# First layer of a two-layer image kernel: statistics moved into the transforms, row loads put ahead, zeroing shared with GpSimd, feature sums taken by VectorE

## The chip, the core and the metric

One core of a Trainium2 chip runs the whole program. The metric is the device time of one execution in microseconds (us). The kernel before takes 17788.97 us, the median of three runs (17787.79 to 17808.69).

Engines are called as in the profile: PE (TensorE), DVE (VectorE), ACT (ScalarE), POOL (GpSimd), SP (the queue that issues the DMAs).

## The reference, cut to what matters

Two layers follow each other on `x` of shape (8, 64, 192, 192), all float32. The change touches the first layer only. Per image the first layer does:

```
h  = group_norm(x)                                   # statistics of the image itself
xf = rfft2(h)[:32, :32]                              # 32 x 32 modes, by matrix products
xf = mix2(gelu(mix1(xf)))                            # small complex channel mixes
h  = irfft2(xf) + h + x                              # back to 192 x 192
f  = gelu(fe_w @ group_norm(h) + fe_b)               # "feats", 64 channels per pixel
gf = mean of f over all pixels                       # feeds a small gate network
gate, four experts out of 16 = top_k(gate_network(gf))
out = h + sum of 2 shared gelu(w @ f + b) / 2 + sum of 4 chosen gelu(w @ f + b) * gate
```

The second layer is a state space scan (Mamba) over all 294912 tokens, a projection, a layer norm and a residual. It reads the first layer's output from `u_dram` and starts when the first layer is through.

## The kernel before, in words

`layer0` handles the eight images one after the other. An image lies in `big` (128 partitions: 64 channels by 2 halves of the height; 18432 columns), loaded by `load_x` (L307 to L312) as nine tiles of 2048 columns, two DMAs of 512 KB each. The same image is also loaded a second time in another layout for the transforms, by `load_rows` (L302 to L305): eight chunks of 8 channels, two DMAs of 576 KB each, into five buffers, of which two are tiles of their own (`xh`) and three lie in `arena`, where the features of the image before are kept until the convolutions have read them.

The stages of an image are:

- **First transform** (PE L380): per chunk 64 recorded matmuls into two of four PSUM banks. ACT copies one half of a chunk's result out (L542), DVE the other half (L653), into `y_w` in `arena`. PE waits for the copy of chunk i-2 before it overwrites the bank for chunk i.
- **Statistics** (DVE L639, `bn_stats`): 48 instructions of 384 columns over `big`, 18 of them (`STAT_EARLY`) run ahead, in the convolutions of the image before, from use 84 (`STAT_AT`) on, one after each accumulation; the other 30 run between the copies of the first transform. `bn_aggr` (L667) and a chain of small steps make the scale of the group norm from them.
- **Second transform** (PE L389), which ACT copies out with the scale (L550, L551), after 8 of its 32 modes PE needs the mean (L396). Then the two mixes (PE L405, L406, L416; DVE adds the bias, L689).
- **Zeroing** (ACT L556): `z_rows`, 12288 columns of `arena`, is set to zero, since the next step writes half of each row only. Then the way back along the height (PE L431, copied out by ACT L561 and DVE L696) and along the width (PE L441; DVE L702 adds it to `big`; ACT L570 sums the squares).
- **Features** (PE L464, ACT L577): 18 pairs of 2 x 512 pixels, gelu into `feats` in `arena`, with the sum over the pair taken by the same ACT instruction (`accum_out`, shown as a separate ACTIVATION_READ_ACCUMULATOR row). DVE adds the 18 sums (L723); PE uses them at L472 after the matmuls of use 1.
- **Convolutions**: 108 uses, 36 for two shared convolutions, then 72 for four experts in six groups of 3 pairs x 4 experts. PE L512, ACT gelu L599, DVE accumulates into `big` (L780). POOL builds the experts' weights (L819 to L823).

SP issues all DMAs in one written order. In the convolutions of image b, after the last use of each pair it stores that pair of `big` to `u_dram` (L331), and loads the rows of image b+1 into a part of `arena` as soon as that part is free (pairs 10, 13 and 16). After each group of three pairs it waits for the stores of the group before and loads the x tiles of image b+1 that fit into the stored columns. The tiles 7 and 8 (of 0 to 8) come after the last store. Only then does it go to the row chunks 5 to 7, whose buffers the first chunks free.

DVE waits for the x tiles by two semaphores: `x_loaded[0]` for tiles 0 to 3 (`X_FIRST = 4`), `x_loaded[1]` for the rest. The two waits are these:

```
if i == 2:
    dve.wait_ge(x_loaded[1], b * (32 * X_LOADS[1]) + 32 * X_LOADS[1])
...
if not last and use >= STAT_AT:
    if done == 0:
        dve.wait_ge(x_loaded[0], b * (32 * X_LOADS[0]) + 64 * X_LOADS[0])
```

Of the kernel before, what the change touches and what calls it, by code (L numbers as in the profile page):

```python
# [8 lines left out]
ALU = mybir.AluOpType  # L9
ACT = mybir.ActivationFunctionType  # L10
# [14 lines left out]
PAD = 3  # L25
# [52 lines left out]
IMG_C = 64  # L78
# [30 lines left out]
N_XLOAD = COLS // XLOAD  # L109
X_FIRST = 4  # L110
STAT_EARLY = 18
STAT_AT = 84
STAT_FIRST = X_FIRST * XLOAD // ROW2
# [4 lines left out]
def layer0(nc, semaphores, d, x, u_dram):  # L118
# [6 lines left out]
    with ExitStack() as ctx:  # L125
# [3 lines left out]
        def sem(name):  # L129
            return semaphores.enter_context(nc.semaphore("f_" + name))  # L130
# [98 lines left out]
        x_loaded = [sem(f"x_loaded{i}") for i in range(2)]  # L229
        X_LOADS = (X_FIRST, N_XLOAD - X_FIRST)  # L230
        u_stored = [sem(f"u_stored{i}") for i in range(2)]
        pad_stored = sem("pad_stored")
        a1_ready, a1_act, a1_dve = sem("a1_ready"), sem("a1_act"), sem("a1_dve")
# [37 lines left out]
        def _(sp):  # L271
# [44 lines left out]
            def image(b, last):  # L316
                for i in range(ROW_BUFS, N_CHC):
                    sp.wait_ge(a1_ready, b * (2 * N_CHC) + 2 * (i - ROW_BUFS + 1))
                    load_rows(b, i)
                if not last:  # L320
                    sp.wait_ge(a1_ready, b * (2 * N_CHC) + 2 * (ROW_BUFS + 1))
                    load_rows(b + 1, 0)
                    sp.wait_ge(conv_done, b * TOP_K + TOP_K)
                    load_rows(b + 1, 1)
                loaded = 0
                for g in range(PAIRS // ROUND):
                    for k in range(ROUND):
                        p = g * ROUND + k
                        wait_summed(sp, b, max(u for u in range(USES) if USE[u][0] == p))
                        for hh in range(2):  # L330
                            sp.dma_start(u_dram[:, bass.ds(b * (2 * COLS) + (PAD + hh * COLS + p * 2 * PIX), 2 * PIX)],  # L331
                                         big[hh * IMG_C:(hh + 1) * IMG_C, p * 2 * PIX:(p + 1) * 2 * PIX]).then_inc(u_stored[g % 2], 16)
                        if not last and p in rows_free:
                            load_rows(b + 1, rows_free[p])
                    if not last and g > 0:
                        sp.wait_ge(u_stored[(g - 1) % 2], b * (PAIRS * 16) + (g - 1) // 2 * (ROUND * 32) + ROUND * 32)
                        while (loaded + 1) * XLOAD <= g * ROUND * 2 * PIX:
                            load_x(b + 1, loaded)
                            loaded += 1
                if not last:  # L340
                    sp.wait_ge(u_stored[1], b * (PAIRS * 16) + PAIRS * 16)
                    while loaded < N_XLOAD:
                        load_x(b + 1, loaded)
                        loaded += 1

            sp.wait_ge(w_ready, 1)
            sp.dma_start(u_dram[:, 0:PAD], st[0:IMG_C, 0, 0:PAD]).then_inc(pad_stored, 16)
            for i in range(ROW_BUFS):
                load_rows(0, i)
            for i in range(N_XLOAD):  # L350
                load_x(0, i)
# [3 lines left out]
            for i in range(2):  # L355
                sp.wait_ge(u_stored[i], PAIRS * 16 * B)
            sp.wait_ge(pad_stored, 16)

# [167 lines left out]
        def _(act):  # L526
# [12 lines left out]
            def image(b):  # L539
# [12 lines left out]
                for k in range(2):  # L552
                    act.wait_ge(l1_ready, b * 2 + k + 1)
                    act.activation(o1[:, k * 512:(k + 1) * 512], ps[2 + k][:, :], ACT.Gelu, bias=mix1_bias[:, :]).then_inc(o1_done, 1)

                act.activation(arena[:, 0:IMG_H * IMG_C], ones[:, 0:1].to_broadcast([128, IMG_H * IMG_C]), ACT.Copy,  # L556
                               scale=0.0).then_inc(zero_done, 1)
                act.wait_ge(zero_done, b + 1)
                for i in range(IMG_C // 4):
# [14 lines left out]
                for p in range(PAIRS):  # L574
                    act.wait_ge(fe_ready, b * PAIRS + p + 1)
                    at = 4 + 2 * (p % 2)
                    act.activation(feats[:, 2 * p * PIX:2 * (p + 1) * PIX], ps_all[:, at:at + 2, :].rearrange("p t x -> p (t x)"), ACT.Gelu,  # L577
                                   bias=fe_bias[:, :], accum_out=fsum[:, p:p + 1]).then_inc(fe_done, 1)
                def gate_activation(i):
# [29 lines left out]
        def _(dve):  # L609
# [30 lines left out]

            def image(b, last):
                own = [0]
# [6 lines left out]

                done = STAT_EARLY  # L650
                for i in range(N_CHC):
                    dve.wait_ge(a1_ready, b * (2 * N_CHC) + 2 * i + 2)
                    dve.tensor_copy(y_w[:, 1, :, :, i * CHC:(i + 1) * CHC].rearrange("p y r c -> p c r y"),  # L653
                                    ps[2 * (i % 2) + 1][0:HALF, :].rearrange("p (c r y) -> p c r y", c=CHC, r=2)).then_inc(a1_dve, 1)
                    if i == 2:
                        dve.wait_ge(x_loaded[1], b * (32 * X_LOADS[1]) + 32 * X_LOADS[1])

                    upto = STAT_EARLY + (STAT_FIRST - STAT_EARLY) * (i + 1) // 2 if i < 2 else \
                        STAT_FIRST + (N_ROW2 - STAT_FIRST) * (i - 1) // (N_CHC - 2)
                    while done < upto:  # L660
                        statistics(done)
                        done += 1

                dve.wait_ge(bn_done, b * N_ROW2 + N_ROW2)
# [20 lines left out]
                for i in range(8):  # L685
# [6 lines left out]
                    ins.then_inc(o2_done, 1)  # L692
                dve.wait_ge(zero_done, b + 1)
                for i in range(IMG_C // 4):
# [26 lines left out]

                dve.wait_ge(fe_done, b * PAIRS + PAIRS)
                dve.tensor_reduce(ftot[:, :], fsum[:, :], AX.X, ALU.add).then_inc(ftot_done, 1)  # L723
# [47 lines left out]
                gate_step = {"attend": attend, "spread": spread, "rank": rank, "weigh": weigh, "normalise": normalise, "pick": choose}  # L771
                done = 0
                for use, (p, e) in enumerate(USE):
# [21 lines left out]
            dve.wait_ge(x_loaded[0], 32 * X_LOADS[0])  # L795
            for i in range(STAT_EARLY):
                statistics(i)
            with dve.Fori(0, B - 1) as b:
                image(b, False)
            image(B - 1, True)  # L800

        @block.gpsimd
        def _(pool):
            lo, hi = slice(0, 64), slice(64, 128)

            def image(b):
                own = [0]

                def step(ins):
# [723 lines left out]
```

## Time and profile before

| what | value |
|---|---|
| median of 3 runs | 17788.97 us |
| profiled execution, device time | 17798.74 us |
| its span, first to last instruction | 17797.0 us |
| mean granted TensorE clock | 0.943 |
| busy: PE, DVE, ACT, POOL | 86%, 92%, 65%, 84% |
| first layer, from the start to its last accumulation | about 2955 us |
| one image of the first layer, from the first statistics ahead in one image to those of the next | about 358 us |

A busy share is a mean over two layers with different limits: the first layer is the first sixth of the span, in which POOL does almost nothing, and the rest is the scan, with DVE and POOL busy throughout. A timeline row reads: start, time taken, engine, line, operation, output<-inputs, count of merged instructions, and in brackets the idle time of that engine ahead of the row and what ended it.

### The profile page before, as it was taken

How to read it: one execution, taken by the hardware profiler on the slowest of the kernel's cores; microseconds unless marked ns; L12 is line 12 of the kernel's file. 1: busy time of each engine (PE TensorE's matmuls, PEld its weight loads, DVE VectorE, ACT ScalarE, POOL GpSimd, SP SyncE). 2: the span in 40 equal slices, each digit the busy share in tenths (PEclk: the TensorE clock that was granted, in tenths of full speed). 3: DMA queues.
4: the chain of work that ended last, by engine and by line, in shares of the span. 5: the costliest groups of instructions: out<-in, count | busy, mean ns of one | idle time of the engine just before them, and what ended most of it. 6: DMA issues, size and time to landing. Idle time of an engine off the chain costs nothing. (4 is left out here: it accounts for less than half of the span.)

```text
span 17797.0 us, 270849 instructions
## 1 busy us (share of the span) xinstructions
PE 15385.0 (86%) x77068; PEld 5387.7 (30%) x77068; DVE 16325.8 (92%) x10849; ACT 11495.0 (65%) x12325; POOL 14901.1 (84%) x6820
## 2 busy tenths in 40 slices
PE   7888787888888888888888888888888888888888
PEld 4554453222222222222222222222222222222222
DVE  5556656999999999999999999999999999999999
ACT  4466556666666666666666666666666666666666
POOL 0000002999999999999999999999999999999999
PEclk9888888999999999999999999999999999999999
DMA  3322332777777777777777777777777777777776
GB/s 88 90 65 66 96 94 78 236 238 239 238 238 239 237 238 237 239 238 236 240 238 236 240 237 238 241 237 238 238 238 239 236 239 239 236 240 238 238 240 219
DMA packets 1188450, 3743.82 MB, mean 210 GB/s; under 512 B 156768, under 2 KB 257232, under 8 KB 1178960
## 3 DMA queue, kind: packets, MB, share of 16 engines
q1 hardware_dynamic: 1188176, 3740.25, 65.9%
q8 instruction: 162, 2.65, 0.1%
q14 instruction: 112, 0.92, 0.0%
HBM read 3550.89 MB, written 188.74 MB: 210 GB/s over the span
## 5 line engine op out<-in xcount | busy, mean ns | idle before, releaser
L1405 POOL TENSOR_TENSOR m_hc<-m_h,m_hc 128x1024 f32<-128x1024 f32 x4608 | 10821.0, 2401 | 12.4 <-DVE m_h L1385 10.8
L1385 DVE TENSOR_TENSOR_SCAN m_h<-m_decay,m_h,m_slots 128x1024 f32<-128x1024 f32 x3168 | 7262.8, 2329 | 0.1
L1120 PE MATMUL m_y_ps<-m_hc,m_ident 64*64 64x512 f32 x36864 | 4691.6, 625 | 2.1 <-POOL m_hc L1405 2.1
L1322 ACT ACTIVATE m_decay<-m_delta,m_a_neg 128x1024 f32<-128x1024 f32 x3168 | 3500.5, 1140 | 627.1 <-DVE m_h L1385 591.2
L1369 DVE TENSOR_TENSOR m_slots<-m_du,m_slots 128x1024 f32<-128x1024 f32 x3168 | 3740.4, 1213 | 158.3 <-PE m_slots L1112 154.0
L1414 POOL TENSOR_TENSOR m_bsb<-m_du,m_bsb 128x1024 f32<-128x1024 f32 x1440 | 3484.8, 2420 | 162.6 <-DVE m_du L1396 162.1
L1112 PE MATMUL m_slots<-m_parts,m_sel 96*128 96x512 bf16 x6336 | 2074.2, 412 | 1521.7 <-DVE m_h L1385 1480.1
L1385 DVE TENSOR_TENSOR_SCAN m_h<-m_slots,m_h,m_bsb 128x1024 f32<-128x1024 f32 x1440 | 3343.8, 2322 | 0.0
L1317 ACT ACTIVATE m_slots<-m_delta,m_a_neg 128x1024 f32<-128x1024 f32 x1440 | 1607.4, 1116 | 2562.0 <-DVE m_h L1385 2562.0
L819 POOL TENSOR_TENSOR f_xh<-f_exp_w,f_pick 128x1024 f32<-128x1024 f32 x32 | 60.9, 1904 | 2691.9 <-DVE f_conv_b L769 2690.0
L1120 PEld LDWEIGHTS m_y_ps<-m_hc,m_ident 64*64 64x64 f32 x36864 | 1203.2, 135 | 2587.4 <-issue 2587.3
L1112 PEld LDWEIGHTS m_slots<-m_parts,m_sel 96*128 96x128 bf16 x6336 | 388.8, 98 | 4231.7 <-DVE m_h L1385 3599.8
L512 PE MATMUL f_ps<-f_arena,f_conv_w 64*64 64x512 f32 x6912 | 987.5, 650 | 336.3 <-DVE f_big L780 239.1
L599 ACT ACTIVATE f_ps<-f_ps,f_conv_b 128x1024 f32<-128x1024 f32 x864 | 931.7, 1088 | 391.2 <-PE f_ps L512 362.4
L1263 ACT ACTIVATE m_delta<-m_proj 128x1024 f32<-128x1024 f32 x288 | 295.0, 1024 | 805.6 <-PE m_proj L1165 805.6
L780 DVE SCALAR_TENSOR_TENSOR f_big<-f_ps,f_gate,f_big 128x1024 f32<-128x1024 f32 x576 | 710.9, 1276 | 52.0 <-ACT f_ps L599 47.6
L1222 ACT ACT_TABLE_LOAD x581 | 745.4, 1283 | 14.9 <-DVE m_w_skip L1361 4.6
L1139 PE MATMUL m_proj<-m_u,m_w_convA 128*128 128x512 f32 x1152 | 649.1, 645 | 119.5 <-DVE m_du L1396 103.2
L1161 PE MATMUL m_proj<-m_e_plus,m_ident 128*128 128x512 f32 x1152 | 685.1, 680 | 7.0 <-ACT m_e_plus L1259 7.0
L1242 ACT ACTIVATE m_e_abs<-m_proj,m_dt_b 128x1024 f32<-128x1024 f32 x288 | 321.0, 1115 | 526.6 <-PE m_proj L1155 526.6
L1162 PE MATMUL m_proj<-m_e_abs,m_ident 128*128 128x512 f32 x1152 | 624.8, 625 | 0.0
L1164 PE MATMUL m_proj<-m_du,m_ident 128*128 128x512 f32 x1152 | 624.0, 625 | 0.0
(229 smaller groups left out, 17318.0 us busy)
## 6 DMA issues: line engine op xcount, KB each, us to landing
m_hc<-c_scratch SPq DMA_DIRECT2D x4608, 512.0 KB, 5.8
m_bsb<-b_scratch SPq DMA_DIRECT2D x1440, 512.0 KB, 4.7
m_u<-u_scratch SPq DMA_DIRECT2D x288, 256.8 KB, 4.0
m_u<-u_scratch SPq DMA_DIRECT2D x288, 256.5 KB, 3.6
f_big<-in_x_dram SPq DMA_DIRECT2D x144, 512.0 KB, 9.6
u_scratch<-f_big SPq DMA_DIRECT2D x288, 256.0 KB, 3.8
m_ures<-u_scratch SPq DMA_DIRECT2D x576, 128.0 KB, 4.5
out_dram<-m_ost SPq DMA_DIRECT2D x576, 128.0 KB, 2.3
```

Of the source, the lines that this page charges most:

```text
L512: mm = pe.matmul(ps[2 * (use % SLOTS) + t][hh * IMG_C:(hh + 1) * IMG_C, :], conv_w[rows, e, rows], feats[rows, (2 * p + hh) * PIX:(2 * p + ...
L599: act.activation(v, v, ACT.Gelu, bias=conv_b[:, e:e + 1]).then_inc(g_done, 1)
L780: dve.scalar_tensor_tensor(h, ps_all[:, at:at + 2, :].rearrange("p t x -> p (t x)"), 1 / SHARED if e < SHARED else gate[:, e - SHARED:e - ...
L1112: mm = pe.matmul(slots[:, n % 2, j * TOK:(j + 1) * TOK], sel[:, j * NS + n, :], parts[q][:, :], start=True, stop=True)
L1120: mm = pe.matmul(y_ps[j * C:(j + 1) * C, r, :], ident[r * C:(r + 1) * C, r * C:(r + 1) * C], hc[r * C:(r + 1) * C, n % RING, j * TOK:(j + ...
L1222: act.preload_act_table_set(name)
L1317: act.activation(slots[:, n % 2, :], delta[q][:, :, :].rearrange("p j t -> p (j t)"), ACT.Exp, scale=a_neg[:, n:n + 1]).then_inc(expy_done, 1)
L1322: act.activation(decay[:, n % A_RING, :], delta[q][:, :, :].rearrange("p j t -> p (j t)"), ACT.Exp, scale=a_neg[:, n:n + 1]).then_inc(exp_ ...
L1369: dve.tensor_tensor(slots[:, n % 2, :], du[q][:, :, :].rearrange("p j t -> p (j t)"), slots[:, n % 2, :], ALU.mult).then_inc(dbu_done, 1)
L1385: dve.tensor_tensor_scan(h[:, n, :], a, b, h[:, n, MAC - 1:MAC], ALU.mult, ALU.add).then_inc(scan_done, 1)
L1405: pool.tensor_tensor(hc[:, n % RING, :], h[:, n, :], hc[:, n % RING, :], ALU.mult).then_inc(hc_done, 1)
L1414: pool.tensor_tensor(b, du[q][:, :, :].rearrange("p j t -> p (j t)"), b, ALU.mult).then_inc(dbuy_done, 1)
```

## The change

Five things are changed, in the first layer alone.

- `X_FIRST` is 7: `x_loaded[0]` now counts seven x tiles. The statistics ahead (`STAT_EARLY`, `STAT_AT`) are gone. DVE waits for all seven tiles before the first copy of the first transform, does 7 `bn_stats` after each of the copies 0 to 4 and 2 after copy 5, and after copy 7 waits for the last two tiles and does the remaining 11.
- SP loads x tiles 7 and 8 of an image in that image's first transform, behind the row chunks 5 and 6, and no longer at the end of the convolutions of the image before.
- ACT zeroes columns 8192 to 12287; POOL zeroes 0 to 8191 when the second transform is done.
- The features' ACT instruction has no `accum_out`; DVE sums each pair with a `tensor_reduce` over 1024 columns.
- DVE's loop runs over all eight images, where the last one had its own copy of the code.

```diff
-X_FIRST = 4
-STAT_EARLY = 18
-STAT_AT = 84
+X_FIRST = 7
+ZERO_SPLIT = 8192
+X_LATE = N_XLOAD - X_FIRST
...
                 for i in range(ROW_BUFS, N_CHC):
                     sp.wait_ge(a1_ready, b * (2 * N_CHC) + 2 * (i - ROW_BUFS + 1))
                     load_rows(b, i)
+                    if i == ROW_BUFS:
+                        sp.wait_ge(u_stored[1], b * (PAIRS * 16) + 16)
+                    if i - ROW_BUFS < X_LATE:
+                        load_x(b, X_FIRST + i - ROW_BUFS)
...
                 if not last:
-                    sp.wait_ge(u_stored[1], b * (PAIRS * 16) + PAIRS * 16)
-                    while loaded < N_XLOAD:
-                        load_x(b + 1, loaded)
-                        loaded += 1
+                    assert loaded == X_FIRST, loaded
...
-                act.activation(arena[:, 0:IMG_H * IMG_C], ones[:, 0:1].to_broadcast([128, IMG_H * IMG_C]), ACT.Copy,
+                act.activation(arena[:, ZERO_SPLIT:IMG_H * IMG_C], ones[:, 0:1].to_broadcast([128, IMG_H * IMG_C - ZERO_SPLIT]), ACT.Copy,
                                scale=0.0).then_inc(zero_done, 1)
-                act.wait_ge(zero_done, b + 1)
+                act.wait_ge(zero_done, b * 2 + 2)
...
-                                   bias=fe_bias[:, :], accum_out=fsum[:, p:p + 1]).then_inc(fe_done, 1)
+                                   bias=fe_bias[:, :]).then_inc(fe_done, 1)
...
-                done = STAT_EARLY
+                done = 0
+                dve.wait_ge(x_loaded[0], b * (32 * X_LOADS[0]) + 32 * X_LOADS[0])
                 for i in range(N_CHC):
                     dve.wait_ge(a1_ready, b * (2 * N_CHC) + 2 * i + 2)
...
-                    if i == 2:
-                        dve.wait_ge(x_loaded[1], b * (32 * X_LOADS[1]) + 32 * X_LOADS[1])
...
+                    while done < min(STAT_FIRST, (i + 1) * 7):
                         statistics(done)
                         done += 1
+                dve.wait_ge(x_loaded[1], b * (32 * X_LOADS[1]) + 32 * X_LOADS[1])
+                while done < N_ROW2:
+                    statistics(done)
+                    done += 1
...
-                dve.wait_ge(fe_done, b * PAIRS + PAIRS)
+                for p in range(PAIRS):
+                    dve.wait_ge(fe_done, b * PAIRS + p + 1)
+                    dve.tensor_reduce(fsum[:, p:p + 1], feats[:, 2 * p * PIX:2 * (p + 1) * PIX], AX.X, ALU.add).then_inc(fsum_done, 1)
+                dve.wait_ge(fsum_done, b * PAIRS + PAIRS)
...
-                    if not last and use >= STAT_AT:
-                        if done == 0:
-                            dve.wait_ge(x_loaded[0], b * (32 * X_LOADS[0]) + 64 * X_LOADS[0])
-                        if done < STAT_EARLY:
-                            statistics(done)
-                            done += 1
-                assert last or done == STAT_EARLY, done
-
-            dve.wait_ge(x_loaded[0], 32 * X_LOADS[0])
-            for i in range(STAT_EARLY):
-                statistics(i)
-            with dve.Fori(0, B - 1) as b:
-                image(b, False)
-            image(B - 1, True)
+
+            with dve.Fori(0, B) as b:
+                image(b)
...
             def image(b):
                 own = [0]
+                pool.wait_ge(a2_ready, b * 4 + 4)
+
+                pool.tensor_tensor(arena[:, 0:1], ones[:, 0:1], ones[:, 0:1], ALU.subtract).then_inc(zero_first, 1)
+                pool.memset(arena[:, 1:ZERO_SPLIT], 0.0).then_inc(zero_done, 1)
```

The store of the padding ahead of the first image now counts on `u_stored[1]`, and SP waits for it once before the first x tile; the counts of the other waits on that semaphore are moved by 16. With `X_FIRST` at 7 the loop over the groups loads the seven tiles at the same places as before.

## Rows read from the trace of the kernel before

**Rows 1.** The span in 40 equal slices, POOL's busy tenths.

```profile
POOL 0000002999999999999999999999999999999999
```

**Rows 2.** Timeline of DVE, end of the convolutions of the first image.

```profile
362.44 33.27 DVE L780 SCALAR_TENSOR_TENSOR f_big<-f_ps,f_gate,f_big 128x1024 f32<-128x1024 f32 x27 [0.17 <-ACT f_ps L599]
410.49 0.56 DVE L639 BATCH_NORM_STATS2 f_st<-f_big 128x6 f32<-128x384 f32 x1 [14.78 <-DMA f_big<-in_x_dram]
...
439.08 7.35 DVE L780 SCALAR_TENSOR_TENSOR f_big<-f_ps,f_gate,f_big 128x1024 f32<-128x1024 f32 x6
```

**Rows 3.** View of line 639, first layer: idle before it, us and times.

```profile
  DMA f_big<-in_x_dram: 225.1, 16
```

**Rows 4.** Timeline of SP's DMA issues, same convolutions.

```profile
399.40 1.70 SPq L312 DMA_DIRECT2D f_big<-in_x_dram  x2
425.66 2.82 SPq L331 DMA_DIRECT2D u_scratch<-f_big  x4
```

**Rows 5.** Timeline of DVE, first transform of the second image.

```profile
471.81 1.94 DVE L639 BATCH_NORM_STATS2 f_st<-f_big 128x6 f32<-128x384 f32 x4 [10.11 <-DMA f_big<-in_x_dram]
...
508.95 2.36 DVE L639 BATCH_NORM_STATS2 f_st<-f_big 128x6 f32<-128x384 f32 x5
511.36 1.45 DVE L667 BATCH_NORM_AGGREGATE f_mv<-f_st 128x2 f32<-128x288 f32 x1
```

**Rows 6.** Timeline of PE, the same first transform and the second.

```profile
444.10 11.09 PE L380 MATMUL f_ps<-f_dft_h,f_xh 96*96 96x64 f32 x128
...
477.07 20.74 PE L380 MATMUL f_ps<-f_dft_h,f_xh 96*96 96x64 f32 x128 [5.56 <-DMA f_xh<-in_x_dram]
...
509.24 7.06 PE L389 MATMUL f_ps<-f_dft_w,f_arena 96*128 96x64 f32 x32 [1.19 <-DVE f_arena L653]
```

**Rows 7.** Stretches: width, PE or all engines busy, PEclk, DMA share, GB/s.

```profile
452.00:462.00 10.00, 10.00 (x120) 1.00 1.06 273
...
482.00:500.00 18.00, 18.00 (x114) 0.50 0.46 103
...
75.00:80.00 5.00, 0.00 (x0) 0.00 (x0) 0.82 (x2) 0.00 (x0) 0.00 (x0) 1.00 1.02 229
```

**Rows 8.** Timeline of all engines, first transform of the first image.

```profile
79.18 8.38 DVE L639 BATCH_NORM_STATS2 f_st<-f_big 128x6 f32<-128x384 f32 x18 [43.32 <-DMA f_big<-in_x_dram]
87.47 0.99 DVE L653 COPY f_arena<-f_ps 96x512 f32<-96x512 f32 x1
...
88.52 25.86 PE L380 MATMUL f_ps<-f_dft_h,f_arena 96*96 96x64 f32 x160 [22.58 <-DVE f_arena L653]
```

**Rows 9.** Timelines of ACT and PE, second image, around the zeroing.

```profile
545.51 10.43 ACT L556 ACTIVATE f_arena<-f_ones 128x12288 f32<-128x12288 f32 x1
...
553.90 2.86 PE L431 MATMUL f_ps<-f_idft_h,f_arena 64*128 64x192 f32 x16 [1.34 <-DVE f_arena L689]
557.01 8.03 PE L431 MATMUL f_ps<-f_idft_h,f_arena 64*128 64x192 f32 x48 [0.25 <-DVE f_arena L696]
566.70 0.92 PE L441 MATMUL f_ps<-f_idft_w,f_arena 128*128 128x192 f32 x4 [1.65 <-ACT f_arena L561]
```

**Rows 10.** Timelines of PE and ACT, second image, features and gate.

```profile
612.59 2.19 PE L464 MATMUL f_ps<-f_big,f_fe_s 64*64 64x512 f32 x16 [0.31 <-ACT f_arena L577]
...
634.01 0.59 PE L472 MATMUL f_ps<-f_ftot,f_g_w 128*128 128x1 f32 x2
...
628.72 1.11 ACT L577 ACTIVATE f_arena<-f_ps,f_fe_bias 128x1024 f32<-128x1024 f32 x1 [0.19 <-PE f_ps L464]
629.73 0.19 ACT L577 ACTIVATION_READ_ACCUMULATOR f_arena<-f_ps,f_fe_bias 128x1 f32 x1
```

**Rows 11.** Costliest groups of the page: busy, mean ns, idle before.

```profile
L1405 POOL TENSOR_TENSOR m_hc<-m_h,m_hc 128x1024 f32<-128x1024 f32 x4608 | 10821.0, 2401 | 12.4 <-DVE m_h L1385 10.8
L1385 DVE TENSOR_TENSOR_SCAN m_h<-m_decay,m_h,m_slots 128x1024 f32<-128x1024 f32 x3168 | 7262.8, 2329 | 0.1
...
L819 POOL TENSOR_TENSOR f_xh<-f_exp_w,f_pick 128x1024 f32<-128x1024 f32 x32 | 60.9, 1904 | 2691.9 <-DVE f_conv_b L769 2690.0
```

More of the change, by code:

```diff
@@ L230, in layer0 @@
         X_LOADS = (X_FIRST, N_XLOAD - X_FIRST)
+        fsum_done = sem("fsum_done")
+        zero_first = sem("zero_first")
         u_stored = [sem(f"u_stored{i}") for i in range(2)]
-        pad_stored = sem("pad_stored")
         a1_ready, a1_act, a1_dve = sem("a1_ready"), sem("a1_act"), sem("a1_dve")
@@ L335, in image @@
                     if not last and g > 0:
-                        sp.wait_ge(u_stored[(g - 1) % 2], b * (PAIRS * 16) + (g - 1) // 2 * (ROUND * 32) + ROUND * 32)
+                        sp.wait_ge(u_stored[(g - 1) % 2], b * (PAIRS * 16) + (g - 1) // 2 * (ROUND * 32) + ROUND * 32 + (g - 1) % 2 * 16)
                         while (loaded + 1) * XLOAD <= g * ROUND * 2 * PIX:
@@ L340, in image @@
                 if not last:
-                    sp.wait_ge(u_stored[1], b * (PAIRS * 16) + PAIRS * 16)
-                    while loaded < N_XLOAD:
-                        load_x(b + 1, loaded)
-                        loaded += 1
+                    assert loaded == X_FIRST, loaded
             sp.wait_ge(w_ready, 1)
-            sp.dma_start(u_dram[:, 0:PAD], st[0:IMG_C, 0, 0:PAD]).then_inc(pad_stored, 16)
+            sp.dma_start(u_dram[:, 0:PAD], st[0:IMG_C, 0, 0:PAD]).then_inc(u_stored[1], 16)
             for i in range(ROW_BUFS):
                 load_rows(0, i)
-            for i in range(N_XLOAD):
+            sp.wait_ge(u_stored[1], 16)
+            for i in range(X_FIRST):
                 load_x(0, i)
@@ L355, in _ @@
             for i in range(2):
-                sp.wait_ge(u_stored[i], PAIRS * 16 * B)
-            sp.wait_ge(pad_stored, 16)
+                sp.wait_ge(u_stored[i], PAIRS * 16 * B + i * 16)
         @block.tensor
@@ L639, in statistics, with image @@
                 dve.bn_stats(st[:, i, :], big[:, i * ROW2:(i + 1) * ROW2]).then_inc(bn_done, 1)
-            def image(b, last):
+            def image(b):
                 own = [0]
@@ L654, in image @@
                                     ps[2 * (i % 2) + 1][0:HALF, :].rearrange("p (c r y) -> p c r y", c=CHC, r=2)).then_inc(a1_dve, 1)
-                    if i == 2:
-                        dve.wait_ge(x_loaded[1], b * (32 * X_LOADS[1]) + 32 * X_LOADS[1])
-                    upto = STAT_EARLY + (STAT_FIRST - STAT_EARLY) * (i + 1) // 2 if i < 2 else \
-                        STAT_FIRST + (N_ROW2 - STAT_FIRST) * (i - 1) // (N_CHC - 2)
-                    while done < upto:
+                    while done < min(STAT_FIRST, (i + 1) * 7):
                         statistics(done)
                         done += 1
+                dve.wait_ge(x_loaded[1], b * (32 * X_LOADS[1]) + 32 * X_LOADS[1])
+                while done < N_ROW2:
+                    statistics(done)
+                    done += 1
                 dve.wait_ge(bn_done, b * N_ROW2 + N_ROW2)
@@ L692, in image @@
                     ins.then_inc(o2_done, 1)
-                dve.wait_ge(zero_done, b + 1)
+                dve.wait_ge(zero_done, b * 2 + 2)
                 for i in range(IMG_C // 4):
@@ L771, in image @@
                 gate_step = {"attend": attend, "spread": spread, "rank": rank, "weigh": weigh, "normalise": normalise, "pick": choose}
-                done = 0
                 for use, (p, e) in enumerate(USE):
```

## The prediction

> **What bounds the kernel now.** I read the slices of the span first: POOL is idle in the first six slices and busy in all later ones [rows 1]. The first layer, which alone is changed, is those six slices and a part of the seventh. Its eight images repeat with a period of about 358 us, so what one image gains counts seven or eight times, and the whole is a small part of 17.8 ms. Then I looked for idle time of DVE in one image. In the convolutions it accumulates 27 uses in 33.27 us, 1.232 us each, up to 395.71 (362.44 + 33.27), and then stands still for 14.78 us until x tiles land; after that each use is followed by a `bn_stats`, and the last use ends at 446.43 (439.08 + 7.35) [rows 2]. The view of the statistics' line says that such waits for tiles sum to 225.1 us over 16 occurrences [rows 3]. The second one per image stands in the first transform, 10.11 us [rows 5]. PE at the same place waits 5.56 us for rows, and its pace halves: 128 matmuls (two chunks) take 11.09 us ahead of the wait and 20.74 behind it [rows 6]. The granted clock in the stretches shows why: 1.00 (2.4 GHz) at 452 to 462, 0.50 (1.2 GHz) at 482 to 500, with PE busy without a gap in both [rows 7]. So the stage is set by three things in turn: the transfers of x, DVE's waits for them, and PE's clock after an idle.
>
> **Convolutions.** Statistics and wait leave them. After use 84 (ending at 395.71) 23 uses remain: 23 x 1.232 = 28.3 us, ending at 424.0 and not 446.4. That takes 22.4 us off this stage, in seven images (the last one has no next). PE's first transform then begins at 444.10 - 22.4 = 421.7.
>
> **What is late next.** DVE now waits for seven tiles ahead of its first copy. Queued behind this wait are all eight copies of the first transform, and PE waits for the first of them in the middle of chunk 2. I work out when tile 6 lands. The order of the transfers is the old one up to it: six pair stores, two row chunks, tiles 4 to 6. Before, from the issue of the first of these stores (425.66 [rows 4]) to the landing of tile 8 (471.81 [rows 5]) 46.15 us pass. Tiles 7 and 8 are now behind it: one tile is 1.05 MB, at 229 GB/s (a stretch of x loads alone [rows 7]) 4.58 us, so 46.15 - 9.16 = 37.0 us. The first store is issued after use 93, 9 x 1.232 us behind use 84, at 406.8. Tile 3, issued at 399.40 as before [rows 4], lands at 410.49 [rows 2], so the queue isn't free at 406.8. Starting at 406.8 the tiles are there at 443.8; starting only when tile 3 has landed, at 447.5. I take 445.0, nearer the lower end, since a part of the 37.0 is the way from an issue to its transfer, which now runs beside tile 3.
>
> **PE behind it.** Chunks 0 and 1 take 11.09 us and the first half of chunk 2 another 2.8, up to 435.6. PE goes on 1.05 us after DVE begins its first copy (87.47 to 88.52 [rows 8]), at 446.05. It has then been idle for 10.4 us, longer than the 5.56 us behind which the clock was found at 0.50. So I count the remaining five and a half chunks at the slow pace, 10.37 us each (20.74 / 2): 57.0 us, and 1.19 us for the last copy: the second transform begins at 504.3, where it began at 509.24 [rows 6]. Of the 22.4 us **4.9 us** remain per image, 7 x 4.9 = 34.5 us. The rest becomes a wait of PE for DVE for tile 6.
>
> **Statistics and row loads.** While DVE works off 7 `bn_stats` at a time (8.38 / 18 = 0.47 us each [rows 8], 3.3 us in a chunk of 10.4) PE hides them. After the last copy 11 are left and not 5: 11 x 0.47 = 5.1 us for 2.36 us, 2.8 us more. PE needs the mean 7.06 us into the second transform, at 516.3; the aggregate ended at 512.8 (511.36 + 1.45 [rows 5]). So 3.5 us of slack become 0.7, and it costs nothing as long as PE is slow; at the full clock it would cost about 3 us per image. On SP the row chunk 5 goes ahead of tiles 7 and 8. It is moved past nothing that is wanted earlier: it comes at 445 + 5, tile 7 and 8 and chunks 6 and 7 behind it at some 5 us each, done at about 470, and PE wants chunk 5 at 446 + 26 = 472. The 5.56 us wait [rows 6] goes. SP's new wait for the last stores stands behind chunk 5 and ahead of tiles that nobody needs before 503. Cost: nothing, by PE's slow pace; at full pace chunk 5 would be asked for at 460, still after 450.
>
> **First image.** DVE started its 18 statistics at 79.18 and its first copy at 87.47 [rows 8]. Now it waits for three more tiles: 79.18 + 3 x 4.58 = 92.9. PE goes on 5.4 us later and is paced by itself behind that (160 matmuls in 25.86 us, the slow pace): **+5.4 us**, once.
>
> **Zeroing.** ACT's 12288 columns take 10.43 us from 545.51 and end at 555.94, while PE is ready at 553.90; it then fills four banks and goes on at 557.01 [rows 9]. ACT's third takes a third, 3.6 us (4096 x 0.85 ns and 0.1). PE then is last: 2.86 + 8.03 = 10.89 us from 553.90 is 564.8, and a copy of 0.8 us brings the next step to about 565.8 and not 566.70: **0.9 us**, in seven images (the first I leave out): 6.3 us. For POOL's 8192 columns the trace of before shows no row. The bounds: ACT's own zeroing, 0.85 ns a column, 7.0 us; POOL's slowest two-operand row, 2401 / 1024 = 2.34 ns, 19.2 us [rows 11]. I take the POOL row of this layer, 1904 / 1024 = 1.86 ns, 15.2 us. It starts at the end of the second transform, 509.24 + 4 x 7.1 = 537.6, and is done at 552.8, ahead of the first copy at 554.6; the mixes on PE, ACT and DVE cover it. At 19.2 us it would be 2.2 us late, and the change would lose 1.3 us here per image.
>
> **Feature sums.** ACT's row ends at 629.83, its accumulator read at 629.92 [rows 10]: 0.09 us saved where PE waits for ACT, once in two pairs (2.19 busy and 0.31 idle, 2.50 us). Nine times 0.09 is 0.8 us; the bounds are 0 (the read is not what PE waits for) and 9 x 0.31 = 2.8 us (the whole wait goes). I take **0.9 us**, in eight images 7.2 us. DVE, idle in this stage, gets 18 sums over 1024 columns. Its price by `bn_stats` is 0.47 x 1024 / 384 = 1.24 us, the upper end is the slowest DVE row with 1024 columns, the scan, 2.33 us [rows 11]; I take 1.24, a reading operation over one tensor in SBUF being nearest. 18 x 1.24 = 22.3 us fit beside 22.5 us of features, and the last ends 1.4 us behind ACT's 629.9, where PE wants the total at 634.0 [rows 10].
>
> **Sum.** -34.5 - 6.3 - 7.2 + 5.4 = -42.6 us. The profiled execution took 17798.74 us (span 17797.0 and 1.74 around it): 17756.1. The median of the runs is lower by a factor of 0.99945: **17746 us**.
>
> **Rivals.** *The clock comes back.* PE would get through the first transform at the pace of 452 to 462. For it: that stretch held 1.00 with the same matmuls. Against it: at 482 to 500 PE was just as busy and stayed at 0.50 [rows 7]. Price: 5.5 chunks at 5.55 us, 30.5 for 57.0, and the second transform in 14.2 for 28.4, less 3 us for the late mean: 37.7 us more per image, 264 in seven, 17482 us. The Trainium skill, page "TensorE: Matmul & The Clock Gate", section "What's actually happening", speaks for this case: "the default state is throttled, and activity releases the throttle." By that rule a PE with work in hand would be released soon after 446; the trace doesn't agree for these matmuls, with 0.50 over 18 us of uninterrupted work.
>
> *The wait only moves.* If the transfers run slower beside convolutions that no longer pause (the 14.78 us pause gave the queue time to empty), tile 6 lands later, at 7 us of total per us. At 451.1 nothing is left: about 17789 us. For it: DMA is the resource that both waits had in common. Against it: the 46.15 us that I scale were measured on a full queue.
>
> *Slower: DVE's sums.* This is decided at the point where PE asks for the total: 18 sums from the first finished pair (about 608) to 634.0 may take 1.42 us each. Beyond that each 0.1 us costs 1.8 us in each of eight images. At the scan's 2.33 us it is 16.4 us an image, 131 in all, 17877 us; the gain is eaten at 1.72 us. Against it: only the scan of all DVE rows with 1024 columns is that slow, the accumulation takes 1.23 us with two operands [rows 2].
>
> **How the numbers follow.** Forecast 0.68, clock 0.05, wait only moved 0.18, slower 0.09. The forecast's own range is 17715 to 17785: 7 x (-1.2 to +2.5) us for tile 6, -15 to +7 for the features, +15 if POOL takes 19 us, and the runs' own spread of 21. The range over the cases is 17695 to 17805; it leaves out the clock's case, most of the slower one and a tail. Faster or slower by over 0.2% (35.6 us, about what a measurement of this kernel tells from no change) begins at 17753 and 17825. The forecast lies only 7 us beyond the first, so 0.18 of its 0.68 go to no change: faster 0.50 + 0.05, no change 0.18 + 0.18, slower 0.09.
>
> **What would show it.** Right: no idle of DVE for tiles in the convolutions; the accumulations 1.23 us apart to the end; one wait of DVE for tiles ahead of the first copy, ending some 21 us behind the last accumulation; PE idle for about 10 us in chunk 2, PEclk 0.50 from there to the mixes; POOL's zeroing over before PE's way back begins; sums of 1.2 us on DVE; a period of about 351 us. Wrong: a granted clock of 1.00 behind that wait, tile 6 past 450, or PE waiting for the total behind use 1.

## The result, and the profile after

The changed kernel takes 17731.74 us (median of 6 runs, 17724.31 to 17741.13), the kernel before 17788.38 us on the same chip: a ratio of 0.9966, interval 0.9955 to 0.9976, so 57 us faster. The prediction was 17746 us. The profiled execution took 17741.13 us, the longest of the six, with a span of 17739.3 us. In it the first layer ends 69.0 us earlier than in the profile of before, and the second layer, which the change does not touch, is 11.4 us longer; over all the profiles of this study the second layer lies between 14841 and 14854 us, so that is its spread.

Summed over the eight images, the first layer's stages changed by these amounts (from the begin of each stage's first instruction to the begin of the next stage's; the smaller ones, together -3.5 us, left out):

| stage | us | per image |
|---|---|---|
| convolutions | -159.8 | -20.8 to -25.4 in seven (mean -22.7), -0.8 in the last |
| first transform, up to DVE's first copy | +121.3 | +7.1 in the first, +14.6 to +17.9 in seven (mean 16.3) |
| way back along the height | -14.5 | -1.0 in five, -8.0 in two, +6.6 in one |
| way back along the width | -8.0 | -3.2 to +0.4 |
| features | -4.5 | -1.2 to +0.2 |

The timeline of DVE in the kernel after, around the end of the first image's convolutions and the second image's first transform (start, width, engine, line, operation, out<-in, shapes, count; in brackets the idle time before it and what ended it):

```profile
379.61 40.97 DVE L784 SCALAR_TENSOR_TENSOR f_big<-f_ps,f_gate,f_big 128x1024 f32<-128x1024 f32 x33
440.94 1.01 DVE L656 COPY f_arena<-f_ps 96x512 f32<-96x512 f32 x1 [20.37 <-DMA f_big<-in_x_dram]
...
499.49 5.12 DVE L641 BATCH_NORM_STATS2 f_st<-f_big 128x6 f32<-128x384 f32 x11
504.65 1.45 DVE L669 BATCH_NORM_AGGREGATE f_mv<-f_st 128x2 f32<-128x288 f32 x1
```

Where [rows 2] had a wait of 14.78 us and statistics between the uses, the accumulations now run through, 40.97 / 33 = 1.24 us each, to 420.58. DVE then stands for 20.37 us. Nearly all that the convolutions gave is spent there. PE at the same place, in its timeline:

```profile
418.12 5.91 PE L382 MATMUL f_ps<-f_dft_h,f_xh 96*96 96x64 f32 x67
426.17 8.71 PE L382 MATMUL f_ps<-f_dft_h,f_xh 96*96 96x64 f32 x61 [2.14 <-issue]
434.67 5.33 PE L382 MATMUL f_ps<-f_dft_h,f_arena 96*96 96x64 f32 x32
442.00 25.86 PE L382 MATMUL f_ps<-f_dft_h,f_arena 96*96 96x64 f32 x160 [2.01 <-DVE f_arena L656]
...
499.78 7.06 PE L391 MATMUL f_ps<-f_dft_w,f_arena 96*128 96x64 f32 x32 [1.19 <-DVE f_arena L656]
```

and in stretches of the same kernel (stretch, width, busy time of PE, PEld, DVE, ACT, POOL with counts, PEclk, DMA share, GB/s):

```profile
418.00:427.00 9.00, 6.85 (x81) 6.60 (x77) 2.54 (x3) 1.09 (x1) 0.00 (x0) 1.00 0.99 264
427.00:442.00 15.00, 13.00 (x86) 12.81 (x85) 1.06 (x2) 4.20 (x4) 0.00 (x0) 0.52 1.08 251
442.00:468.00 26.00, 26.00 (x163) 26.00 (x163) 15.45 (x32) 2.08 (x2) 0.00 (x0) 0.50 0.87 182
```

This is not what the prediction saw. PE waits for DVE's copy 2.01 us and not 10.4, because it has been at the slow pace since about 427.7, ahead of that wait: 61 matmuls take 8.71 us, where 67 took 5.91. What came before the fall is a gap of 2.14 us that ends with "issue": no semaphore that the profile shows was waited for. It stands behind the 67th recorded matmul of the transform in every image but the first (1.6 to 2.1 us). In [rows 6] the same 128 matmuls ran through in 11.09 us.

### The profile page after: what moved, and what is told of

It is laid out like the page before. It is cut to its first block, busy times and chain, and to the rows that moved or that the text cites. A ratio compares the mean times of both kernels' runs of the same rounds, so it can differ in the third digit from the quotient of the medians.

```text
span 17739.3 us, 271240 instructions
## 1 busy us (share of the span) xinstructions
PE 15459.7 (87%) x77068; PEld 5503.3 (31%) x77068; DVE 16524.6 (93%) x10993; ACT 11422.1 (64%) x12181; POOL 14968.8 (84%) x6836
## 4 chain that ended last, share of the span: by engine, by line
POOL 29%; issue 23%; DMA 10%; DVE 10%; PE 6%; ACT 3%; SPq 3%; POOLq 0%; DVEq 0%; ACTq 0%
POOL m_hc L1402 18%; DMA m_hc<-c_scratch 10%; POOL m_bsb L1411 8%; DVE m_h L1382 8%; PE m_slots L1109 1%; ACT m_slots L1314 1%; POOL m_pc L1416 1%; POOL m_ost L1421 1%; SPq L1083 1%; PE m_y_ps L1117 1%; PE m_proj L1158 1%; DVE m_slots L1366 1%; PE m_proj L1159 1%; ACT m_decay L1319 1%; PE m_proj L1161 1%
## 5 line engine op out<-in xcount | busy, mean ns | idle before, releaser
L1117 PE MATMUL m_y_ps<-m_hc,m_ident 64*64 64x512 f32 x36864 | 4628.7, 616 | 98.1 <-POOL m_hc L1402 88.6
L1411 POOL TENSOR_TENSOR m_bsb<-m_du,m_bsb 128x1024 f32<-128x1024 f32 x1440 | 3551.4, 2466 | 162.9 <-DVE m_du L1393 161.9
L1158 PE MATMUL m_proj<-m_e_plus,m_ident 128*128 128x512 f32 x1152 | 758.6, 747 | 7.0 <-ACT m_e_plus L1256 7.0
L1219 ACT ACT_TABLE_LOAD x581 | 745.4, 1283 | 15.2 <-DVE m_w_skip L1358 4.6
```

The costliest lines, as they stand in the source:

```text
L1117: mm = pe.matmul(y_ps[j * C:(j + 1) * C, r, :], ident[r * C:(r + 1) * C, r * C:(r + 1) * C], hc[r * C:(r + 1) * C, n % RING, j * TOK:(j + ...
L1158: pe.matmul(proj[:, j, :], ident[:, :], e_plus[:, j, :], start=True, stop=False)
L1411: pool.tensor_tensor(b, du[q][:, :, :].rearrange("p j t -> p (j t)"), b, ALU.mult).then_inc(dbuy_done, 1)
```

## The experiments

**The three parts alone.** e1 and e2 are the kernel before with one part each, e3 is the kernel after with the two other parts taken back.

```diff
# e1_zero_only: before with
-    act.activation(arena[:, 0:IMG_H * IMG_C], ...
+    act.activation(arena[:, ZERO_SPLIT:IMG_H * IMG_C], ...
+    pool.memset(arena[:, 1:ZERO_SPLIT], 0.0).then_inc(zero_done, 1)
# e2_sums_only: before with
-    ..., accum_out=fsum[:, p:p + 1]).then_inc(fe_done, 1)
+    dve.tensor_reduce(fsum[:, p:p + 1], feats[...], AX.X, ALU.add)
# e3_stats_only: after without either
```

> The kernel before with the zeroing alone split between ACT and POOL. If the edits add up independently, the way back along the height loses about 1.0 us in each of the images in which PE runs at 2.4 GHz there (12.8 to 11.8 us in the two profiles), so -6 to -8 us in all, and the last and first image, where that step took 19.8 us at half the clock before, either stay (-7 us in sum) or come down to 11.8 us as in the changed kernel (-23 us in sum). Rival: the zeroing was hidden beside DVE's bias adds, then 0 us.

> The kernel before with the feature sums alone moved from ACT to DVE. If the accumulator read was on the path between PE and ACT: 0.1 us per two pairs, 0.9 us per image, -5 to -9 us in all. Rival, the read was not on the path, PE sets the pace: 0 us. Rival, DVE's 18 sums end after PE asks for the total: slower by some us per image, which the changed kernel's profile speaks against (sums 1.2 us each, done 4 us ahead of use).

> The changed kernel with the zeroing all on ACT and the feature sums on ACT again, so the moved statistics and loads alone. If the move gives what is left after the other two: -40 to -50 us against the kernel before. If the gain of the changed kernel comes mostly from the other two edits, by the phases of the clock: -20 us or less.

Measured: e1 17762.11 us, ratio 0.9988 (0.9979 to 0.9997), -25 us; e2 17773.15, 0.9993 (0.9984 to 1.0002), -14 and not resolved; e3 17749.47, 0.9979 (0.9970 to 0.9988), -38; before, shared by them, 17787.44. The statistics carry most of the gain. The three add up to -77 and not to the -57 of the whole change; a likely part of the difference is the slow way back shown below, which before's profile has twice and neither e1's nor e3's has, so that it counts in both. e2's features stage is 6.9 us shorter over the eight images. Of e1's profile 33 us are in the two ways back. Six images give 1.0 us on the height, as worked out; the rest is the clock. The way back along the height, in the first image of before and then of e1:

```profile
189.81 18.82 PE L431 MATMUL f_ps<-f_idft_h,f_arena 64*128 64x192 f32 x64 [1.34 <-DVE f_arena L689]
```

```profile
192.02 10.66 PE L433 MATMUL f_ps<-f_idft_h,f_arena 64*128 64x192 f32 x64 [1.32 <-DVE f_arena L691]
203.79 0.92 PE L443 MATMUL f_ps<-f_idft_w,f_arena 128*128 128x192 f32 x4 [1.10 <-ACT f_arena L563]
```

The same 64 matmuls take 18.82 us at a granted clock of 0.50 and 10.66 at 1.00. The idle time ahead of them is the same, and the second image of before had 1.34 us there as well and kept its clock [rows 9]. This slow step comes in two images of before's profile, one of after's, none of e1's or e3's, three of e4's. One such step is 7 to 8 us, so it may also be a part of the runs' spread. e3, with the old zeroing, was free of it too, so that the new zeroing prevents it is not shown.

**e4: the wait for the tiles later.** The kernel after, with DVE's wait for the seven tiles moved behind its copy of chunk 3.

```diff
-    dve.wait_ge(x_loaded[0], b * (32 * X_LOADS[0]) + 32 * X_LOADS[0])
     for i in range(N_CHC):
...
-        while done < min(STAT_FIRST, (i + 1) * 7):
+        if i == 3:
+            dve.wait_ge(x_loaded[0], b * (32 * X_LOADS[0]) + 32 * X_LOADS[0])
+        while done < min(STAT_FIRST, max(i - 2, 0) * 10):
```

> The changed kernel, but DVE waits for the seven x tiles only after its copy of chunk 3 and then does 10 statistics per copy. Theory: the wait ahead of the first copy stops PE in chunk 2, PE falls to half the clock and stays there; without the stop PE runs chunks 0 to 4 at 5.5 us each and meets the rows of chunk 5 as they land. Then the second transform begins 20 to 27 us earlier per image, and the first image gains 20 to 25 us: -160 to -280 us against the changed kernel, the larger end if the clock also holds through the second transform. Rival: the transfers alone set the end of the first transform and the half pace is hidden behind them: within 20 us of the changed kernel. Rival: the clock falls in the transforms in any case, with or without a stop: -60 to -160 us.

Measured: 17704.83 us, 0.9951 (0.9937 to 0.9965), -83 us. PE's timeline in e4:

```profile
397.49 5.91 PE L382 MATMUL f_ps<-f_dft_h,f_xh 96*96 96x64 f32 x67
405.26 10.02 PE L382 MATMUL f_ps<-f_dft_h,f_xh 96*96 96x64 f32 x61 [1.86 <-issue]
415.07 30.93 PE L382 MATMUL f_ps<-f_dft_h,f_arena 96*96 96x64 f32 x192
```

DVE's wait is gone and nothing stops PE, yet it is at 161 ns a matmul from the gap on. So DVE's wait is not what halves the clock here; the theory that it is falls. In the profiles its first layer is 22.9 us shorter than that of the kernel after: 20.4 of it in the first image, whose transform no longer waits for the tiles; the first transforms of the other seven gain some 2 us each, which two more slow ways back (above) take up.

**e5, e6, e8, e9: give PE heavy work.** Matmuls of 128x512 into the idle bank ps[6], which nothing reads: e5 has 12 in the kernel after at the wait in chunk 2; e6 has 5 in e4 ahead of chunk 2; e8 is e6 with 12 more spread over the first transform and 4 ahead of the second; e9 is e6 in the first image too, with 2 ahead of the second transform.

```diff
# e6_later_busy: e4 with
     for i in range(N_CHC):
...
+        if i == 2 and not first:
+            for _ in range(5):
+                pe.matmul(ps[6][:, :], group_avg[:, :], exp_w[:, 0:8, :], start=True, stop=True)
         for a in range(2):
```

> The changed kernel with 12 matmuls of 128x512 (group_avg by eight experts' weights into the idle bank ps[6]; nothing reads them) ahead of TensorE's wait for DVE's copy in chunk 2, from the second image on. Theory A (the transforms keep the level of the clock that they find, a short idle stretch costs it, heavy matmuls bring it back): some four of the twelve at 1.9 us, the rest at about 0.86 us, some 14.5 us, of which 2 lie beside the wait; then 5.5 chunks at 5.65 us and not 10.34 (-25.8), the second transform about 13 us shorter; -26 us per image, about -180 us on the changed kernel, about 17550 us. Rival B (the transforms cannot hold the full clock here): half pace comes back once the twelve are done, +12.5 us per image, about 17820 us. Rival C (the clock holds, but the rows from HBM are now late): between the two, with TensorE waiting for a DMA of f_xh or f_arena.

> The kernel with DVE's later wait (e4_wait_later) and 5 matmuls of 128x512 that nothing reads ahead of chunk 2 of the first transform, some 10 us behind the issue gap at which the clock fell; from the second image on. Theory A: they cost 9 us, 6 chunks gain 4.7 us each (-28) and the second transform 13: -32 us per image, about 17480 us. Rival B: +9 us per image, about 17770 us. Rival C: the rows from HBM are late at full pace, TensorE waits for a DMA, and the clock falls again there: between -15 and +5 us per image, 17600 to 17740 us.

> e6_later_busy with one more such matmul behind each half of a chunk from chunk 2 on (12), and 4 ahead of the second transform. Theory A as it stands (the level holds without them): they only cost 12 x 0.86 + 4 x 0.86 = 13.8 us per image, so about 95 us slower than e6_later_busy. Rival B (without heavy matmuls among them the transforms lose the clock): the clock holds here and not in e6_later_busy: 9 + 14 us of cost against 28 + 13 gained, about -18 us per image on e4_wait_later, about 17575 us, and faster than e6_later_busy. If not even these hold the clock: 9 + 16 x 1.9 = 40 us per image slower, about 17985 us.

> e6_later_busy with its five matmuls in the first image too, and two more of 128x512 that nothing reads ahead of the waits before the second transform. The first image runs its six last chunks at full pace (-28 us, +9 for the five): about -20 us. Theory A' (the second transform starts at the full clock where the idle 1.19 us before it is filled, and loses it some 5 us later, as in e8_later_busy_more): -2 to -5 us per image: about 17510 us. Rival: two do not hold the clock over that stretch, and only the first image gains: about 17535 us.

Measured, with before at 17785.24 (e9: 17794.67): e5 17616.66 us, 0.9901 (0.9885 to 0.9918); **e6 17555.77 us, 0.9876 (0.9860 to 0.9893)**; e8 17575.65, 0.9881 (0.9865 to 0.9898); e9 17574.39, 0.9874 (0.9857 to 0.9890). Stretches and PE's timeline of e6:

```profile
404.00:415.00 11.00, 10.61 (x62) 10.26 (x63) 1.58 (x2) 3.35 (x3) 0.00 (x0) 0.50 1.08 276
415.00:420.00 5.00, 5.00 (x10) 2.12 (x9) 0.46 (x1) 0.00 (x0) 0.00 (x0) 0.78 1.07 209
435.00:440.00 5.00, 5.00 (x62) 5.00 (x60) 5.00 (x11) 0.76 (x1) 0.00 (x0) 1.00 1.03 206
```

```profile
414.21 5.99 PE L373 MATMUL f_ps<-f_exp_w,f_group_avg 128*128 128x512 f32 x10
420.03 16.45 PE L385 MATMUL f_ps<-f_dft_h,f_arena 96*96 96x64 f32 x192
436.32 11.04 PE L385 MATMUL f_ps<-f_dft_h,f_xh 96*96 96x64 f32 x128
448.73 8.25 PE L385 MATMUL f_ps<-f_dft_h,f_arena 96*96 96x64 f32 x64 [1.36 <-DMA f_arena<-in_x_dram]
458.17 7.06 PE L394 MATMUL f_ps<-f_dft_w,f_arena 96*128 96x64 f32 x32 [1.19 <-DVE f_arena L658]
```

The five matmuls (ten records) bring the clock back within 5.99 us, and the transform then runs 320 matmuls at 86 ns, up to the next idle stretch, 1.36 us, behind which PEclk is 0.50 again (the last 64 take 8.25 us). Four of the seven later images have such a wait for rows (1.36 to 5.03 us); the three others hold 1.00 to the end of the first transform. So e6 comes 76 us short of what theory A said, and e5, whose first transform held 1.00 from the twelve matmuls to its end, 67: the second transform gains almost nothing (0.4 us at most), with 1.19 us of idle time ahead of it and 0.50 behind. e8 and e9 show that filling this does not pay. e8 is 20 us behind e6, where theory A said 95; its second transform gave back 4.5 to 5.3 us in each of the seven images. In e8 the second transform began at 1.00 and fell at about 472.4, some 5 us into it, without any idle time that the trace shows; in e9 the two matmuls took 3.45 us, and the second transform gained 0.8 to 4.2. The first image gained nothing in e9 either: faster chunks only met the rows of chunk 5 earlier, with a wait of 18.75 us. e6 beats both kernels, by 229 us against before.

**e7: is the idle time the cause?** The kernel before, in which PE also waits, between the two halves of chunk 1, for ScalarE's copy of the first.

```diff
+    if i == 1 and a == 1 and not first:
+        pe.wait_ge(a1_act, b * N_CHC + 2)
```

> The kernel before, with one wait added: from the second image on TensorE waits in chunk 1, between its two halves, for ScalarE's copy of the first half, which leaves it idle for some 1.5 to 2 us. Theory A (a short idle stretch inside the transform costs the full clock): the granted clock falls there and not at the wait for the rows of chunk 5; 3.5 chunks are 4.7 us longer each (+16), of which the row wait of 5.6 us takes up its own length: +11 to +13 us per image, about 17870 us. Rival D (the idle stretch is not what costs the clock): the clock stays at 1.00 up to the row wait, which hides the 2 us: within 10 us of the kernel before.

Measured: 17873.42 us, 1.0048 (1.0032 to 1.0065), +88 us. Timeline of PE and stretches in e7:

```profile
434.95 8.37 PE L382 MATMUL f_ps<-f_dft_h,f_xh 96*96 96x64 f32 x96
444.59 4.11 PE L382 MATMUL f_ps<-f_dft_h,f_xh 96*96 96x64 f32 x32 [1.27 <-ACT f_arena L544]
448.49 30.93 PE L382 MATMUL f_ps<-f_dft_h,f_arena 96*96 96x64 f32 x192
```

```profile
440.00:445.00 5.00, 3.73 (x45) 3.59 (x43) 1.42 (x2) 3.17 (x3) 0.00 (x0) 1.00 0.94 227
445.00:450.00 5.00, 5.00 (x40) 5.00 (x40) 1.26 (x2) 0.00 (x0) 0.00 (x0) 0.61 1.11 303
460.00:470.00 10.00, 10.00 (x65) 10.00 (x65) 2.73 (x6) 1.03 (x1) 0.00 (x0) 0.50 1.07 217
```

An idle time of 1.27 us, and nothing else new, took the clock from 1.00 to 0.50 about 1.5 us after PE went on: the 192 matmuls that took 16.48 us in before's trace take 30.93. The seven images have such waits of 1.11 to 1.74 us, and in each the clock fell; from the first to the second transform they are 9.7 to 11.7 us longer than in before's trace, 75.6 us in all. The medians' 88 is 12.6 us an image.

**e10, e11: why there is a gap.** Around its 67th matmul PE gets a packet of instructions (queue 8, 16 KB). By the queue's view, in half-microsecond stretches, it starts 5.4 to 5.9 us behind the start of the second image's transform in the kernel after, 4.5 to 5.0 in e4, but 2.4 to 2.9 in before. Over the seven later images it is 4.7 to 5.5 us in the kernel after and in e4, each with the gap, and 1.8 to 3.5 in before, without it but for 0.37 us in one image. SP issues tiles 4 and 5 7.3 us ahead of that start in e4 (390.18) and 11.9 us ahead of it in before (432.23). Both experiments load tile 5 with tile 6; e10 is built on e4 and moves DVE's wait on to chunk 5, e11 is the kernel after and nothing else.

```diff
# e11_after_tile: after with (e10_tile_later: e4 with)
     while (loaded + 1) * XLOAD <= g * ROUND * 2 * PIX:
-        load_x(b + 1, loaded)
+        if loaded != 5:
+            load_x(b + 1, loaded)
         loaded += 1
+        if loaded == 7:
+            load_x(b + 1, 5)
```

> e4_wait_later with tile 5 of the rows for the statistics loaded with tile 6, some 19 us later (1.05 MB less in the DMA queues ahead of the first transform), DVE's wait for the tiles moved on from chunk 3 to chunk 5 with 13 statistics per copy so that it costs nothing. Theory F (the issue gap of TensorE behind the 67th matmul is an instruction fetch that comes late behind the loads): the packet of queue 8 lands at 2 to 3 us behind the transform's start and not at 4.5 to 5.5, the gap goes, the granted clock holds 1.00 up to the next wait for a DMA: 8 to 26 us per image, 17520 to 17650 us. Rival G (the gap belongs to TensorE's own stream of instructions, which it now runs through faster, and not to the loads): gap of 1 to 2.1 us as in e4_wait_later, half pace from there, within 15 us of 17705 us.

> The changed kernel with one edit: tile 5 is loaded with tile 6, not with tile 4. Theory F (a late instruction fetch behind the loads makes the issue gap): no gap, chunks 0 and 1 at full pace; TensorE then stands at chunk 2 until DVE, which waits for the last of the seven tiles, has copied chunk 0: idle some 11 to 15 us, the clock falls in that idle time. If the changed kernel's first transform is set by the landing of the tiles and not by the gap, as the prediction has it, it is not faster: the tiles land 0 to 4.5 us later, 17730 to 17765 us. Rival H (the clock lost at the gap did cost the changed kernel time): faster than it, under 17715 us.

Measured: e10 17626.83 us, 0.9905 (0.9888 to 0.9921); e11 17752.62, 0.9979 (0.9969 to 0.9988). In e10 the packet starts 1.0 to 1.5 us behind the transform's start, and PE in e10:

```profile
401.01 11.09 PE L385 MATMUL f_ps<-f_dft_h,f_xh 96*96 96x64 f32 x128
411.94 16.48 PE L385 MATMUL f_ps<-f_dft_h,f_arena 96*96 96x64 f32 x192
432.77 10.50 PE L385 MATMUL f_ps<-f_dft_h,f_xh 96*96 96x64 f32 x64 [4.35 <-DMA f_xh<-in_x_dram]
```

The gap is gone in all seven images, and the full pace lasts until rows are late (4.35 us). What e10 was to have for nothing it pays for: DVE's statistics now end late, PE waits 4.38 us for the mean in the second transform, and from there to the mixes it is 34.1 us in every image, against 29.4 in e4. So the gap goes with the loads ahead of the packet; that they hold it up in the queues is the likely reading, but the packet's own request time is not in the trace. PE in e11:

```profile
417.66 11.09 PE L385 MATMUL f_ps<-f_dft_h,f_xh 96*96 96x64 f32 x128
428.59 2.88 PE L385 MATMUL f_ps<-f_dft_h,f_arena 96*96 96x64 f32 x32
443.26 25.87 PE L385 MATMUL f_ps<-f_dft_h,f_arena 96*96 96x64 f32 x160 [11.78 <-DVE f_arena L659]
...
501.04 7.06 PE L394 MATMUL f_ps<-f_dft_w,f_arena 96*128 96x64 f32 x32 [1.19 <-DVE f_arena L659]
```

Without the gap PE does what the prediction described: full pace up to the middle of chunk 2, 11.78 us idle, and half pace behind it. And it is no faster than the kernel after: the second transform begins 501.04 - 417.66 = 83.4 us behind the first, against 81.7. The 1.7 us are those by which the tiles land later: PE goes on with chunk 2 25.6 us behind that start, against 23.9, and from there it is 57.8 us to the second transform in both. The clock lost at the gap had cost the changed kernel nothing, since chunks 0 to 2 only reach the wait for the tiles later.

**e12: the same means without the change.** The kernel before, with 7 such matmuls ahead of PE's wait for the rows of chunk 5.

```diff
+    if i == ROW_BUFS and not first:
+        for _ in range(7):
+            pe.matmul(ps[6][:, :], group_avg[:, :], exp_w[:, 0:8, :], start=True, stop=True)
     pe.wait_ge(xh_loaded[i % ROW_BUFS], ...)
```

> The kernel before with 7 matmuls of 128x512 that nothing reads ahead of TensorE's wait for the rows of chunk 5, from the second image on; nothing of the change. Theory A: they fill the idle 5.6 us, the clock holds, chunks 5 to 7 take 5.65 us each and not 10.34: -14 us per image, less some 0.5 us of matmuls that outlast the wait: about 17695 us. Rival C: at full pace the rows of chunks 6 and 7 come too late, TensorE waits for a DMA again and the clock falls there: 0 to -5 us per image, 17750 to 17790 us.

Measured: 17708.43 us, 0.9958 (0.9942 to 0.9975), -81 us. PE in e12:

```profile
465.64 6.23 PE L370 MATMUL f_ps<-f_exp_w,f_group_avg 128*128 128x512 f32 x14
472.35 5.65 PE L383 MATMUL f_ps<-f_dft_h,f_xh 96*96 96x64 f32 x64 [0.49 <-DMA f_xh<-in_x_dram]
478.24 5.65 PE L383 MATMUL f_ps<-f_dft_h,f_xh 96*96 96x64 f32 x64 [0.24 <-DMA f_xh<-in_x_dram]
483.72 5.60 PE L383 MATMUL f_ps<-f_dft_h,f_arena 96*96 96x64 f32 x64
```

The wait of 5.56 us [rows 6] is filled but for 0.49, and chunks 5 to 7 take 5.65 us each, not 10.4. Five of the seven later images look like this; in the two others the clock fell at a wait for rows (0.92 and 0.61 us), where waits of 0.70, 0.83 and 1.30 us cost nothing in three of the five. Three lines that compute nothing bring the kernel before at least as much as the whole change did.

## Why the prediction was right, and where it was not

The time came out 14 us below the forecast, inside its own range. That it came so near is in part luck: in the profiles the first layer gained 69.0 us and not 42.6, and the second layer, by its own spread, took 11.4 of it back. The steps, one by one:

- **Convolutions**, -22.4 us an image: measured -22.7 in the mean, -20.8 to -25.4.
- **Tile 6**, 21.0 us behind the last accumulation: measured 440.94 - 420.58 = 20.4, and 19.3 to 21.4 over the seven images. So the heart of the forecast holds: the first transform gives most of the gain back to a wait for the tiles.
- **PE behind it.** This step failed in its cause. It had PE at full pace up to chunk 2, idle for 10.4 us, and the clock lost in that idle time. The clock was lost some 14 us earlier, at an issue gap that the prediction didn't have, and PE was idle for 2.0 us. The end of the step holds all the same: the second transform was put at 504.3 - 424.0 = 80.3 us behind the last accumulation and came 79.2 behind it, since either way five and a half chunks follow the copy at half pace. e11, with the gap removed, is the prediction's own picture, at much the same time. A right number had hidden a wrong step.
- **The size per image**, -4.9 us: convolutions and the next first transform together gave 4 to 12 us, seven images some 48 us and not 34.5. The step above, 79.0 us in the mean of the seven and not 80.3, explains 9 of the 14. Another 4 come from the choice of the second image: from the last accumulation to the second transform it has 62.8 us before the change, and the seven images 63.4 in the mean.
- **Statistics behind the last copy**, costing nothing: 11 of them in 5.12 us; from the second transform to the mixes it is 29.4 us before and after. Right, at half pace.
- **First image**, +5.4 us: measured +7.1 at the first copy.
- **Zeroing**, -0.9 us an image: -1.0 on the height (the prediction's own 564.8 and 0.8 make 565.6, not 565.8, and so 1.1). POOL's price was too high: the trace of after shows `MEMSET ... 128x8191 f32` in 6.92 us, where 15.2 were taken from a two-operand row and 7.0 was the lower bound. What the term missed is on the other side: a way back at half pace, 7 to 8 us, in two images of before's profile and one of after's.
- **Feature sums**, -7.2 us in all: -6.9 in e2's stage, -4.5 in the whole change. DVE's sum takes 19.18 / 16 = 1.20 us (1.24 taken); it ends ahead of the gate.
- **Rivals.** The clock did not come back by itself, the wait did not eat everything, and DVE's sums were not slow. The first was dismissed on the right evidence: PE at 0.50 over work without a pause. What was missing was the question which work does bring it back. The Trainium skill, page "TensorE: Matmul & The Clock Gate", section "What's actually happening", says that activity releases the throttle. e6 agrees: with its five matmuls the clock came to 1.00 within 6 us. The trace of the kernel after doesn't agree for the two transforms: over them the clock stayed at 0.50 from 427.7 to 529.2, with PE busy for 97.3 of these 101.5 us.

## What to carry over

In a stage of small matmuls, look at every idle stretch of TensorE of a microsecond or more, not only at the long ones: in e7 waits of 1.1 to 1.7 us cost some 11 us each. Where such a wait can't be removed, a few large matmuls that nothing reads, put into it or right behind it, were worth more than the change itself; they only pay where a long run of matmuls follows and its data is there. And when a forecast of time comes out, its steps still want testing: find the moment at which the clock falls, and what stood just before it.

## What the runs showed of the hardware

- TensorE can stand idle with "issue" behind it and no line of the kernel to blame: 1.6 to 2.1 us in the kernel after. An instruction packet that comes late is the likely reason; loading one tile of 1.05 MB together with the next one (e10, e11) brought the packet forward and removed the gap.
- A short idle stretch does not always cost the clock: 1.34 us ahead of the way back did in the first image of before and did not in the second. In e12 0.61 us did and 1.30 us did not. From the second image on, of all idle stretches of TensorE over 1 us long that came at a clock of 1.00 between the start of a first transform and that of the second, in any trace here, only two (1.28 and 1.30 us, both in e12) were not followed by the fall to 0.50 ahead of PE's next wait.
- The clock can fall without idle time in the trace: in e8 at about 472.4, in the second transform.
- The PEclk column shows 1.00 before the first change it has recorded: the first 128 matmuls of the program take 20.71 us, the half pace, under a PEclk of 1.00.
